# Attention: scores and first products issued one by one in another order

**Trace summary.** The page is one execution under the profiler, slowest core; times in us unless marked ns, Lnnn a source line. Parts: engine busy times, 40 slices in busy tenths (PEclk is TensorE's granted clock), DMA queues, the critical chain, the costliest instruction groups (busy, mean ns, idle before and its releaser), DMA issues. The chain is left out here.

```text
span 4458.2 us, 76671 instructions
## 1 busy us (share of the span) xinstructions
PE 3728.1 (84%) x22952; PEld 1889.7 (42%) x22952; DVE 3662.3 (82%) x4565; ACT 2774.1 (62%) x5027; POOL 846.5 (19%) x535
## 2 busy tenths in 40 slices
PE   7978888888888888888888888888858888888888
PEld 5642222222222222222222222222217777777777
DVE  6658888888888888888888888888838898888987
ACT  3427777777777777777777777777733333333332
POOL 5420000000000000000000000000016666666664
PEclk9979999999999999999999999999968998999989
DMA  7990022103013102201310300311021112111120
GB/s 258 338 266 25 30 48 59 30 24 77 30 30 71 36 28 49 53 30 36 71 30 28 74 30 30 59 48 30 28 62 48 58 61 67 61 57 57 57 67 32
DMA packets 217884, 286.38 MB, mean 64 GB/s; under 512 B 25521, under 2 KB 127921, under 8 KB 217778
## 3 DMA queue, kind: packets, MB, share of 16 engines
q1 hardware_dynamic: 217778, 285.33, 22.9%
HBM read 165.69 MB, written 118.49 MB: 64 GB/s over the span
## 5 line engine op out<-in xcount | busy, mean ns | idle before, releaser
L676 DVE TENSOR_REDUCE half_max<-first_ps 128x2 f32<-128x1024 f32 x2048 | 2413.4, 1221 | 447.2 <-PE first_ps L578 447.0
L651 ACT ACTIVATE probs<-score_ps 128x512 f32<-128x512 f32 x4096 | 2223.6, 594 | 706.3 <-PE score_ps L603 602.7
L603 PE MATMUL score_ps<-q_s,k_s 49*128 49x512 f32 x4096 | 928.8, 450 | 468.8 <-ACT probs L651 464.6
L613 PE MATMUL pv_ps<-probs,v_s 128*32 128x512 f32 x8192 | 1101.2, 610 | 0.0
L578 PE MATMUL first_ps<-k_s,q_s 48*128 48x512 f32 x4096 | 926.8, 448 | 21.2 <-PEq L630 13.2
L603 PEld LDWEIGHTS score_ps<-q_s,k_s 49*128 49x128 f32 x4096 | 387.9, 186 | 935.7 <-ACT probs L651 926.2
L578 PEld LDWEIGHTS first_ps<-k_s,q_s 48*128 48x128 f32 x4096 | 388.4, 186 | 835.1 <-issue 744.7
L1022 POOL TENSOR_TENSOR num<-num,rden 128x1024 f32<-128x1024 f32 x32 | 78.0, 2438 | 3016.6 <-DMA rden<-rden_d 3016.6
L894 ACT ACTIVATE tanh<-fc_ps,b_half 128x512 f32<-128x512 f32 x256 | 176.3, 689 | 740.5 <-PE fc_ps L846 544.0
L1003 POOL TENSOR_TENSOR a_lo<-act_f,a_hi 128x512 fp32r<-128x512 f32 x256 | 360.9, 1410 | 296.7 <-DVE a_hi L953 296.7
L846 PE MATMUL fc_ps<-h_hi,w_hi 128*128 128x512 f32 x512 | 221.8, 433 | 144.8 <-DVE h_lo L941 141.9
(11 more groups left out here) (84 smaller groups left out, 2913.6 us busy)
## 6 DMA issues: line engine op xcount, KB each, us to landing
q_s<-q_hi_d SPq DMA_DIRECT2D x512, 64.0 KB, 2.1
o_d<-o_sb SPq DMA_DIRECT2D x128, 256.0 KB, 2.0
x_in<-x_in SPq DMA_DIRECT2D x32, 512.0 KB, 5.2
q_hi_d<-q_hi SPq DMA_DIRECT2D x32, 512.0 KB, 3.5
q_lo_d<-q_lo SPq DMA_DIRECT2D x32, 512.0 KB, 4.3
v_d<-v_f SPq DMA_DIRECT2D x32, 512.0 KB, 4.5
k_s<-k_hi_d SPq DMA_DIRECT2D x128, 128.0 KB, 4.3
v_s<-v_d SPq DMA_DIRECT2D x32, 512.0 KB, 6.5
```

What stands on the lines that cost most here:

```text
L603: pe.matmul(bank(s, 2 * a + h)[:, :], k_s[g][at, a, t * P:(t + 1) * P], q_s[g][at, a, :], start=True, stop=True).then_inc(scored, 1)
L613: last = pe.matmul(pv_ps[h * VC:(h + 1) * VC, :], v_s[g][:, t, h, :], probs[s % 2][:, h, :], start=t == 0, stop=t == KT - 1)
L651: nc.scalar.activation(probs[s % 2][:, u, :], bank(s, u)[:, :], ACT.Exp).then_inc(exped, 1)
L676: dve.reduce_max(half_max[g % 2][:, :, a * TT + t, keys], first_ps[keys][:, :, :], AX.X)\
```

**Old kernel.**

| what | value |
|---|---|
| median of 3 runs | 4452.72 us (4445.42 to 4458.49) |
| profiled execution | 4460.31 us |
| its span in the trace | 4458.2 us |
| TensorE busy (matmul) | 3728.1 us, 84% |
| VectorE busy | 3662.3 us, 82% |
| ScalarE busy | 2774.1 us, 62% |
| mean granted TensorE clock | 0.961 |

**Computes.**

```python
k = xd @ k_w.T + k_b            # xd: depthwise convolution of x, stride 2
v = xd @ v_w.T + v_b
...
att = jnp.einsum('bhnd,bhmd->bhnm', q, k) * scale
att = jax.nn.softmax(att, axis=-1)
out = jnp.einsum('bhnm,bhmd->bhnd', att, v)
...
x = _layernorm(x + attention(x))
x = _layernorm(x + ffn(x))      # ffn: layernorm, 256 -> 1024, silu, 256; residual + 0.5 * z
```

**Modification.** TensorE's two helpers take one matmul u (0 to 3) of a step in place of a pair. A score waits for its own bank alone: the wait counts u + 1 exponentials in place of the pair's 2a + 2. The first products keep one wait for each pair. The order in a step was F F, S S, F F, S S and the weighted sum; it becomes S S, F F, S, F F, S and the weighted sum. The other engines' programs stay.

```diff
@@ -563,21 +563,23 @@
 
         @block.tensor
         def _(pe):
-            def first(n, part, keys):
+            def first(n, part, u):
 
                 g, r = part // KT % G, part % KT
                 n1 = n + part // STEPS
-                if r == 0 and keys == 0:
+                keys, h = u // 2, u % 2
+                if r == 0 and u == 0:
                     pe.wait_ge(q_loaded[g], QL * (n1 + 1))
                     if isinstance(n1, int) and n1 == 0:
                         pe.wait_ge(kv_loaded[g], KVL)
                 t, a = r // 2, r % 2
-                pe.wait_ge(first_used, 2 * (STEPS * n + part) + keys + 1)
-                for h in half_rows:
-                    at = slice(h * HALF, h * HALF + KROWS)
-                    last = pe.matmul(first_ps[keys][:, h, :], q_s[g][at, a, t * P:(t + 1) * P],
-                                     k_s[g][at, a, keys * 512:(keys + 1) * 512], start=True, stop=True)
-                last.then_inc(first_mm, 1)
+                if h == 0:
+                    pe.wait_ge(first_used, 2 * (STEPS * n + part) + keys + 1)
+                at = slice(h * HALF, h * HALF + KROWS)
+                done = pe.matmul(first_ps[keys][:, h, :], q_s[g][at, a, t * P:(t + 1) * P],
+                                 k_s[g][at, a, keys * 512:(keys + 1) * 512], start=True, stop=True)
+                if h == 1:
+                    done.then_inc(first_mm, 1)
 
             def turn_max(n, s):
 
@@ -587,21 +589,20 @@
                     pe.wait_ge(exped, 4 * (STEPS * n + s + 1) + 2 + RING)
                 pe.transpose(bank(s + 1, 4)[0:TT * HG, 0:P], neg_max[g % 2][:, :], ident[:, :]).then_inc(turned, 1)
 
-            def scores(n, s, a, more):
+            def score(n, s, u, more):
 
                 n, s = (n + 1, 0) if s == STEPS else (n, s)
-                g, t = s // KT, s % KT
-                if t == 0 and a == 0:
+                g, t, a, h = s // KT, s % KT, u // 2, u % 2
+                if t == 0 and u == 0:
                     pe.wait_ge(m_loaded[g], 1 + ML * (n + 1))
                 behind_turn = t == AFTER
-                if behind_turn and a == 1 and (more or s + KT - 2 < STEPS):
+                if behind_turn and u == 2 and (more or s + KT - 2 < STEPS):
                     pe.wait_ge(row_up, 1 + G * n + g + 2)
-                near = behind_turn and a == 0
-                pe.wait_ge(exped, 4 * (STEPS * n + s) + 2 * a + 2 + near)
-                for h in half_rows:
-                    at = slice(h * HALF, h * HALF + KROWS + 1)
-                    pe.matmul(bank(s, 2 * a + h)[:, :], k_s[g][at, a, t * P:(t + 1) * P],
-                              q_s[g][at, a, :], start=True, stop=True).then_inc(scored, 1)
+                near = behind_turn and u < 2
+                pe.wait_ge(exped, 4 * (STEPS * n + s) + u + 1 + near)
+                at = slice(h * HALF, h * HALF + KROWS + 1)
+                pe.matmul(bank(s, u)[:, :], k_s[g][at, a, t * P:(t + 1) * P],
+                          q_s[g][at, a, :], start=True, stop=True).then_inc(scored, 1)
 
             def weigh(n, s):
 
@@ -618,11 +619,19 @@
                 for s in range(STEPS):
                     ahead = more or s + LEAD < STEPS
                     follow = more or s + 1 < STEPS
-                    for a in half_rows:
-                        if ahead:
-                            first(n, s + LEAD, a)
-                        if follow:
-                            scores(n, s + 1, a, more)
+                    if follow:
+                        score(n, s + 1, 0, more)
+                        score(n, s + 1, 1, more)
+                    if ahead:
+                        first(n, s + LEAD, 0)
+                        first(n, s + LEAD, 1)
+                    if follow:
+                        score(n, s + 1, 2, more)
+                    if ahead:
+                        first(n, s + LEAD, 2)
+                        first(n, s + LEAD, 3)
+                    if follow:
+                        score(n, s + 1, 3, more)
                     weigh(n, s)
                     if s % KT == TURN and (more or s + KT < STEPS):
                         turn_max(n, s)
@@ -630,12 +639,12 @@
             pe.sem_inc(first_used, 2)
             pe.sem_inc(exped, RING)
             for part in range(LEAD):
-                for keys in half_rows:
-                    first(0, part, keys)
+                for u in range(4):
+                    first(0, part, u)
                 if part - LEAD == TURN - KT:
                     turn_max(0, part - LEAD)
-            scores(0, 0, 0, True)
-            scores(0, 0, 1, True)
+            for u in range(4):
+                score(0, 0, u, True)
             with pe.Fori(0, NB - 1) as n:
                 one_block(n, True)
             one_block(NB - 1, False)
```

**Estimate beforehand.** The prediction took a TensorE-ScalarE loop to bound attention: links 0.44 + 0.65 + 0.43 + 1.00 = 2.52 us, plus 0.05, 2.595 with the transpose. Savings of 287 and some 30 us gave 4,140 us, range 4,050 to 4,230.

**After the run.** Change in run time: -5.1%.

The changed kernel takes 4223.89 us (median of 4 runs, 4217.13 to 4227.69), against 4452.67 before in the same comparison: ratio 0.9485, 95% interval 0.9467 to 0.9504, 229 us less. One execution of all that follow, 4291.88 us at a granted clock of 0.938, was in a slow state and is left out. The profiled execution took 4227.69 us, its span is 4225.9 us and the granted clock 0.959 (0.961 before).

A forecast was written before the change was run, and what follows sets the result against it.

The forecast's parts named there:

- point forecast: Whole kernel: 4,140 us, from 287 us saved over 1,024 attention steps and some 30 us more.
- first score to first exponential: Attention loop: the time from the scores to ScalarE's first exponential, read before the change and kept at 0.44 us.
- exponential and hand-over: Attention loop: ScalarE's first exponential and its hand-over to the waiting score, kept at 0.65 us.
- last score(s) to the weighted sum: Attention loop: the last two scores' time on TensorE before the weighted sum, kept at 0.43 us.
- weighted sum: Attention loop: TensorE's weighted sum up to the next step's first matmuls, kept at 1.00 us.
- added, since seven matmuls must be issued ahead of the fourth score: TensorE: issuing them takes some 1.1 to 1.15 us, about the 1.09 to the exponential's end, so 0.05 is added.
- plain step: Attention step without the transpose: 2.57 us expected, from a loop remainder of 2.52 plus 0.05.
- mean of a group of eight: Attention: 2.595 us a step expected, counting the transpose that one step in eight has.
- mean of a group before: Attention before the change: about 2.875 us, since one step in eight has the transpose, 0.20 longer.
- the 0.33 us leave the loop: Attention loop: with the first two scores straight behind the weighted sum, their 0.33 us wait behind the products goes.
- some 30 us: End of a step: further gain over the kernel if a lone fourth score lets the weighted sum begin sooner.
- The feared way to slower: TensorE: lone scores break row-half pairing; about 0.4 us each, step 2.95, kernel 4,530 us; slower given chance 0.04.

**Why the prediction was right in its direction and too high in its gain.**

The measured time, 4223.89 us, lies inside the forecast range of 4050 to 4230, at its upper edge; the gain was 229 us and not the 313 of the point forecast.

**The main cause, as forecast.** A step of attention is a loop between TensorE and ScalarE: the new step's first score; its first exponential; the score that waits for the bank which that exponential empties (the last two before the change, the fourth alone after it); and the weighted sum, which stands behind that score in TensorE's program. Before, a pair of first products (those over which VectorE takes the softmax's maximum, twelve steps ahead) stood in that loop, between the weighted sum and the first score. The change moves it to where the last score waits for the exponential, and the step went from 2.85 to 2.60 us (2.870 to 2.645 as a mean over eight steps, and 0.225 times 1,024 steps is 230 us, the whole of the gain). With all four products behind the first two scores, ahead of the last two, and the old waits of a pair kept, the kernel took 4228.17 us, nearly all of the gain; with a wait for each score's own bank in the old order it took 4451.76 us, nothing of it (ratio 1.0001, 0.9985 to 1.0017). That the exponential is a link was shown by shortening it: with half of the columns of a step's first exponential left out in 30 of 32 steps it took 0.22 us less, and the kernel 4059.25 us. TensorE's and VectorE's work was the same there, so neither engine's own work held the step at 2.60.

**The links, forecast and measured.** All figures are us in a step:

| term | forecast | measured |
|---|---|---|
| first score to first exponential | 0.44 | 0.54 |
| exponential and hand-over | 0.65 | 0.65 |
| last score(s) to the weighted sum | 0.43 | 0.42 |
| weighted sum | 1.00 | 0.99 |
| added, since seven matmuls must be issued ahead of the fourth score | 0.05 | 0 |
| plain step | 2.57 | 2.60 |
| mean of a group of eight | 2.595 | 2.645 |
| mean of a group before | 2.875 | 2.870 |

**The step that failed: "the 0.33 us leave the loop".** The forecast took out the whole time by which the scores stood behind the first pair of products, 0.33, and kept 0.44 from the first score to the first exponential. The products left, but a part of their price stayed in their place. The 0.44 was read where the scores followed a pair of products. The pair that comes first behind the weighted sum takes 0.10 us more to its reader: before, VectorE's maxima began 0.54 after the products at that place; after, ScalarE begins 0.54 after the scores there, and with all four products between the pairs of scores also 0.54. So 0.23 left the loop in place of 0.33, which is 0.10 times 1,024 = 102 us of the gain. The trace of the kernel before had the sign of it: the products behind the weighted sum had records of 0.50 us, the scores behind them 0.40. With the 0.10 carried over, the four links would have come to 2.62 by that trace.

**The other terms.** The 0.05 was added because the matmuls ahead of the fourth score were thought to take 1.1 to 1.15 us to issue, about as long as the wait for the exponential. It was not needed: TensorE's weight load for the fourth score waits 0.41 us for ScalarE and goes 1.19 into the step, so by the trace it could have gone at 0.78. This error ran against the one above and made up for half of it, so it is in part luck that the time lies inside the range. The "some 30 us" that a lone fourth score might bring, by letting the weighted sum begin sooner, did not come, since a lone score takes 0.42 to the weighted sum and a pair 0.43. A term was missing: once in eight steps ScalarE copies the weighted sum out. Before, that lay in its idle time; now a step with the copy takes 2.71 from first exponential to first exponential (2006.43 to 2009.14), some 0.1 more than the plain 2.60, which is 0.1 / 8 times 1,024 = 13 us.

**The feared way to slower did not happen.** It had lone scores break the pairing of the row halves, so that a score, two products and a score would run one behind another. The forecast priced this at 2.95 us a step. In the trace the third score and the pair of products behind it start 0.02 us apart (2003.87 and 2003.89), and the following wait of 0.41 shows that there is time to spare.

**TensorE is not the limit, though it looks full.** Its matmuls show as busy in 996 of 1000 us after the change. With a pair of first products left out in each step, and so half of the keys out of the maximum, but VectorE's passes kept, the kernel took 4231.02 us, no less than the 4223.89 with them, and the wait ahead of the fourth score's weight load grew by 0.24 us, from 0.41 to 0.65. The Trainium skill, page "Perfetto Trace Analysis", section "Identifying the Most-Contended Engine", says that the busy share of matmuls is not a good measure of TensorE's headroom, and that the share of peak matmul work and the busy share of weight loads are to be used instead. The trace agrees as to the second: the weight loads fill 386 of the same 1000 us.

**What the own waits are for.** Each score's wait for its own bank brings nothing in the old order, and an order with all four products between the two pairs of scores reached 4228.17 us without it. The order of the change, with products between the third and the fourth score, needs it: with the waits of a pair put back in that order, the kernel took 4551.18 us, about 2% more than before the change, since the third score and the products behind it then also wait for the first exponential, and the loop gets 0.33 us longer (2.93 in place of 2.60).

**What to carry to other kernels.**

In a steady loop between two engines, write down the links from one instruction to the same one a step later, and ask of each piece of in-order work whether it stands in a link or in a wait; moving it from one to the other pays, and how busy an engine shows does not tell. When a piece leaves a place, size its neighbour by what the same place costs, not by what the neighbour cost where it stood. A finer wait pays only if the work that it lets go early stood in the loop: here it brought nothing in the old order, where one score went early, and 327 us in the order of the change, where a score and a pair of products do.

**What the runs showed of the hardware that was not expected.**

A pair of matmuls on the two row halves takes 0.50 us in the trace as the first behind the weighted sum, behind the transpose or behind a wait, and 0.40 behind another such pair; to its reader it is 0.54 and 0.44. In the 0.40 case the weight load starts ahead of the matmul (products: load at 2003.40, matmul at 2003.63), in the 0.50 case with it (scores: both at 2005.89).

The Trainium skill, page "TensorE: Matmul & The Clock Gate", section "The mechanism", says that TensorE pulls a weight load ahead of running matmuls when its rows do not conflict or it can go to the background buffer. The trace agrees in that the products' load starts 0.23 us ahead of them, while the scores are running. The scores then running use the same two row halves, so the first of the two conditions does not explain it here. The scores behind the weighted sum have no such early load. Whether this is what costs the 0.10 us was not tried by itself and stays open.

A lone score costs the weighted sum behind it as long a wait, 0.42 us, as a pair does, 0.43.
